# Cross attention and a mixture of experts on one core: the logits ahead of the output product, two maxima behind the sums, the reciprocal widened by GpSimd, late statistics of the residual in the expert stage

### Which function is being tuned?

```python
# B=64 batches, S=128 tokens, D=128, 77 keys, 16 heads of 8; 32 experts of 64, top 4
def attention(xn, ctx, prob, mask):                 # xn = layernorm(x)
    q, k, v = split(xn @ wq + bq), split(ctx @ wk + bk), split(ctx @ wv + bv)
    logits = einsum('bhqd,bhkd->bhqk', q, k) / sqrt(8) + (1 - mask)[:, None] * -1e9
    attn = softmax(logits) * prob[:, None]
    return merge(einsum('bhqk,bhkd->bhqd', attn, v)) @ wo + bo

x = x + tanh(g_xattn) * attention(layernorm(x), ctx, prob, mask)
xt = layernorm(x)                                   # its statistics: those of the residual
gates = sigmoid(xt @ expert_sel.T)                  # the best 4 of 32 are kept, the others are 0
scores = relu(einsum('nd,edf->nef', xt, keys)) * gate_full[:, :, None]
x = x + tanh(g_ffn) * einsum('nef,efv->nv', scores, values)
```

### Which lines change?

On TensorE the logits of batch t come ahead of the output product of batch t-3. On VectorE the first two maxima of batch t come right behind the sums of t-1, and the reciprocal and the sum of the residual behind them. The widening of the reciprocal from 16 heads to 128 columns moves from ScalarE to GpSimd, where it is a product with ones. The statistics of the residual are taken in attention only for batches 0 to 24; those of 25 to 40 and 41 to 63 are taken in the second halves of the first two expert groups (two, then three a block), and the reciprocal root of the last cut, now 24 to 63, is taken in the third group instead of the first.

```diff
@@ -49,9 +49,9 @@
 X_CUTS = [0, 4, 8, 16, 28, 44, 64]
 FILL = 3
 MID = 7
-FIRST = 20
+FIRST = 24
 SHARE = 5
-NORM_CUTS = [0, 8, 16, 44, 84, 128]
+NORM_CUTS = [0, 8, 16, 44, 88, 128]
 STRIP = 4 * DH
 CTX_COLS = KREM + KMAIN + P
 KWIDE = KEYS + KREM
@@ -444,13 +444,13 @@
                         pe.wait_ge(magn_ready, 3)
                         pe.matmul(ps[:, bank_d, 3 * P:3 * P + 3], ones[:], magn[:], start=True, stop=True).then_inc(magn_shared, 1)
                     project_qk(t + 1, q, (slot + 1) % RING4, used4(1))
+                if batch(t):
+                    logits()
                 if batch(t - 3):
                     pe.wait_ge(oT_ready, t - 2)
                     pe.wait_ge(gated_w, 3)
                     after(pe, vremm_ready, min(t - 1, B) if isinstance(t, int) else t - 1)
                     pe.matmul(ps[:, bank_v, HALF * STRIP + P:HALF * STRIP + 2 * P], oT[:], wo_g[:], start=True, stop=True).then_inc(r_done, 1)
-                if batch(t):
-                    logits()
                 if batch(t - 1):
                     turn_d(t - 1, q)
                     project_v(t - 1, (slot - 1) % RING4)
@@ -654,10 +654,6 @@
                     after(act, qk_done, min(t + 1, B) if isinstance(t, int) else t + 1)
                     cols = slice(0 if batch(t + 2) else P, 2 * P if batch(t - 2) else P)
                     act.copy(ct[:, p, cols], ps[:, bank_c, 2 * P + cols.start:2 * P + cols.stop]).then_inc(ct_copied, 1)
-                if batch(t - 1):
-                    act.wait_ge(rsum_ready, t)
-                    after(act, ct_done, t + 3)
-                    act.copy(rexp[:], rsum[:, q, :, None].broadcast_to([P, H, DH])).then_inc(rexp_ready, 1)
                 if batch(t):
                     after(act, rsum_ready, t - 1)
                     after(act, w_ready, t - 1)
@@ -717,8 +713,6 @@
                             copy_g(i + 1)
                     if group(i + 2):
                         if f == 11:
-                            if isinstance(i, int) and i == FIRST // TILES - 3:
-                                act.wait_ge(norm_ready[4], 1)
                             normed(i + 2)
 
             def extra(t):
@@ -747,6 +741,7 @@
             act.wait_ge(x1_ready, B)
             for i in range(3):
                 body(i, i % 2)
+            act.wait_ge(norm_ready[4], 1)
             with act.Fori(1, GROUPS // 2 - 2) as k:
                 body(k * 2 + 1, 1)
                 body(k * 2 + 2, 0)
@@ -844,16 +839,21 @@
                 if batch(t - 1):
                     dve.wait_ge(exp_done[1], t)
                     dve.tensor_reduce(sums[:, q, HALF:H], heads_of(soft[:, q, HALF * KEYS:H * KEYS]), AX.X, ALU.add).then_inc(sumb_ready, 1)
+                if isinstance(t, int) and t == SHARE:
+                    dve.wait_ge(magn_shared, 1)
+                    dve.wait_ge(q_ready, t + 2)
+                    dve.tensor_scalar(magn_all[:], ps[:, bank_d, 3 * P:3 * P + 3], 1.0, None, ALU.mult).then_inc(magn_read, 1)
+                if batch(t):
+                    for r in range(2):
+                        dve.wait_ge(lg_done[r], t + 1)
+                        dve.tensor_reduce(negmax[:, p, 4 * r:4 * r + 4],
+                                          heads_of(ps[:, bank_lg[r], 0:4 * KEYS]),
+                                          AX.X, ALU.max, negate=True).then_inc(max_ready[r], 1)
+                if batch(t - 1):
                     dve.wait_ge(sumb_ready, t)
                     dve.wait_ge(exp_done[0], t)
                     after(dve, rexp_ready, t - 2)
                     dve.reciprocal(rsum[:, q, :], sums[:, q, :]).then_inc(rsum_ready, 1)
-                if batch(t - 4):
-                    token_stats2(t - 4)
-                if isinstance(t, int) and t == SHARE:
-                    dve.wait_ge(magn_shared, 1)
-                    dve.wait_ge(q_ready, t + 2)
-                    dve.tensor_scalar(magn_all[:], ps[:, bank_d, 3 * P:3 * P + 3], 1.0, None, ALU.mult).then_inc(magn_read, 1)
                 if batch(t - 3):
                     b = bass.ds(t - 3, 1)
                     dve.wait_ge(r_done, t - 2)
@@ -861,11 +861,6 @@
                     dve.tensor_tensor(x_all[:, b, :].rearrange("p o d -> p (o d)"), ps[:, bank_v, HALF * STRIP + P:HALF * STRIP + 2 * P], xb[:, q, :],
                                       ALU.add).then_inc(x1_ready, 1)
                 if batch(t):
-                    for r in range(2):
-                        dve.wait_ge(lg_done[r], t + 1)
-                        dve.tensor_reduce(negmax[:, p, 4 * r:4 * r + 4],
-                                          heads_of(ps[:, bank_lg[r], 0:4 * KEYS]),
-                                          AX.X, ALU.max, negate=True).then_inc(max_ready[r], 1)
                     for r in range(2, 4):
                         dve.wait_ge(lg_done[r], t + 1)
                         dve.tensor_reduce(negmax[:, p, 4 * r:4 * r + 4],
@@ -1009,17 +1004,22 @@
                     hidden(i, f)
                     if f == 10 and group(i - 1):
                         residual(i - 1, 1 - p, uses)
-                    if isinstance(i, int) and i == 0 and f == 9:
-                        dve.wait_ge(bn2_ready, B)
-                        variance(4)
-                    if isinstance(i, int) and i == 0 and f == 11:
-                        root_guess(4)
-                        root_better(4, 0)
-                    if isinstance(i, int) and i == 0 and f == 12:
-                        root_better(4, 1)
-                    if isinstance(i, int) and i == 0 and f == 13:
-                        root_better(4, 2)
-                        offsets(4, 13)
+                    if isinstance(i, int) and i < 2 and f >= BLOCKS // 2:
+                        first = FIRST + 1 + i * BLOCKS + (2 + i) * (f - BLOCKS // 2)
+                        for u in range(first, min(first + 2 + i, B)):
+                            token_stats2(u)
+                    if isinstance(i, int) and i == 2:
+                        if f == 8:
+                            dve.wait_ge(bn2_ready, B)
+                            variance(4)
+                        if f == 11:
+                            root_guess(4)
+                            root_better(4, 0)
+                        if f == 12:
+                            root_better(4, 1)
+                        if f == 13:
+                            root_better(4, 2)
+                            offsets(4, 13)
                     if group(i + 1):
                         if f == 0:
                             low_x(i + 1, 1 - p)
@@ -1056,6 +1056,8 @@
                     dve.wait_ge(late_in, 16)
                     magnitude(1, values_raw[:])
                     magnitude(2, selT)
+                if 3 <= t < FILL * UNROLL:
+                    token_stats2(t - 3)
                 if t == 3:
                     dve.wait_ge(x_in[4], 16)
                 if 3 <= t < 7:
@@ -1076,10 +1078,12 @@
                     gates_more(0)
                     gates_rank(0)
                     gates_kept(0)
-                if t == B + 2:
-                    token_stats2(B - 1)
-
-            steps(dve, step, extra, early=lambda i, j: late_stats(i * UNROLL + j + 36))
+
+            def early_stats(i, j):
+                token_stats2(i * UNROLL + j - 3)
+                late_stats(i * UNROLL + j + 36)
+
+            steps(dve, step, extra, early=early_stats)
             body(0, 0, 0)
             body(1, 1, 0)
             body(2, 0, 0)
@@ -1127,6 +1131,11 @@
                     pool.tensor_tensor(kblk[:, q].rearrange("p (c e) k -> p c e k", e=2), free_dims(kT[:, q, :], (0, 2), (KREM, 2), (1, KEYS)),
                                        headmask[:].rearrange("p (c e) -> p c e", e=2)[:, :, :, None].broadcast_to([P, 2, 2, KEYS]),
                                        ALU.mult).then_inc(kblk_ready, 1)
+                if batch(t - 1):
+                    pool.wait_ge(rsum_ready, t)
+                    pool.tensor_tensor(rexp[:], rsum[:, q, :, None].broadcast_to([P, H, DH]), ones[:].rearrange("p (h d) -> p h d", d=DH),
+                                       ALU.mult).then_inc(rexp_ready, 1)
+                if batch(t + 1):
                     pool.tensor_scalar(mask16[:, q, :], mask_in[:, q, :], -1.0, MASK_SCALE,
                                        ALU.add, ALU.mult).then_inc(mask16_ready, 1)
                 if batch(t - 2):
```

### Where does the old version spend its time?

How to read it: one execution, slowest core, us unless ns; L and a number is a source line. 1 busy time by engine, 2 the same in 40 slices (tenths; PEclk the granted TensorE clock), 3 DMA queues, 4 the chain that set the end, 5 groups by cost and what they waited for, 6 DMA issues and landing times.

```text
span 752.7 us, 22462 instructions
## 1 busy us (share of the span) xinstructions
PE 714.9 (95%) x6014; PEld 436.6 (58%) x6014; DVE 605.6 (80%) x1525; ACT 543.8 (72%) x1929; POOL 585.4 (78%) x873
## 2 busy tenths in 40 slices
PE   8898999999999999999759899999999999999997
PEld 6575777776777777777524344444444444444443
DVE  4999999999899999999749776666776766777653
ACT  4798999999999999999624556565555556555553
POOL 2768987888987878787726788888888888888885
PEclk9999999999999999999969999999999999999999
DMA  9421222222222222222058698878899878889983
GB/s 354 134 62 51 67 64 70 57 70 57 64 67 65 63 68 59 70 57 66 7 120 196 144 219 210 196 196 202 203 221 216 209 189 200 200 200 227 221 199 91
DMA packets 69681, 102.18 MB, mean 136 GB/s; under 512 B 16896, under 2 KB 52096, under 8 KB 69120
## 3 DMA queue, kind: packets, MB, share of 16 engines
q1 hardware_dynamic: 68192, 94.55, 51.5%
q10 hardware_dynamic: 1440, 7.03, 2.3%
HBM read 96.31 MB, written 5.24 MB: 135 GB/s over the span
## 4 chain that ended last, share of the span: by engine, by line
PE 67%; DVE 14%; ACT 10%; issue 6%; POOL 1%; DVEq 1%; ACTq 0%; POOLq 0%
PE ps L520 7%; PE ps L522 7%; PE ps L521 7%; PE ps L536 7%; PE ps L537 7%; PE ps L538 7%; ACT soft L625 5%; PE ps L436 3%; PE ps L359 3%; DVE negmax L866 2%; PE ps L414 2%; PE ps L393 2%; DVE sums L846 2%; PE ps L371 2%; DVE negmax L871 2%
## 5 line engine op out<-in xcount | busy, mean ns | idle before, releaser
L1156 POOL TENSOR_TENSOR hid_lo<-hid,hid_hi 128x512 f16<-128x512 f32 x256 | 293.0, 1158 | 76.8 <-ACT hid_hi L699 67.6
L699 ACT CAST hid_hi<-hid 128x512 f16<-128x512 f32 x256 | 156.6, 617 | 163.1 <-DVE hid L998 162.9
L998 DVE SCALAR_TENSOR_TENSOR hid<-ps,gates_wide 128x512 f32<-128x512 f32 x256 | 176.0, 688 | 109.4 <-PE ps L522 73.5
L625 ACT ACTIVATE soft<-ps,negmax 128x77 f32<-128x77 f32 x512 | 158.2, 336 | 9.7 <-DVE negmax L866 8.1
L1106 POOL TENSOR_TENSOR wmain<-soft,prob_g 128x512 f32<-128x512 f32 x64 | 76.0, 1187 | 59.7 <-ACT soft L625 56.8
L625 ACT ACTIVATION_READ_ACCUMULATOR soft<-ps,negmax 128x1 f32 x512 | 111.3, 217 | 0.0
L522 PE MATMUL ps<-x_hi,keys_lo 128*128 128x512 f16 x256 | 98.5, 385 | 0.0
L521 PE MATMUL ps<-x_lo,keys_hi 128*128 128x512 f16 x256 | 98.5, 385 | 0.0
L520 PE MATMUL ps<-x_hi,keys_hi 128*128 128x512 f16 x256 | 98.4, 384 | 0.0
L536 PE MATMUL ps<-hid_hi,values_hi 128*128 128x512 f16 x256 | 97.5, 381 | 0.7 <-ACT hid_hi L699 0.5
L537 PE MATMUL ps<-hid_hi,values_lo 128*128 128x512 f16 x256 | 97.5, 381 | 0.0
(11 more groups left out here) (155 smaller groups left out, 1534.2 us busy)
## 6 DMA issues: line engine op xcount, KB each, us to landing
gates_wide<-gates_dram SPq DMA_DIRECT2D x256, 256.0 KB, 7.5
mask_in<-in_mask SPq DMA_DIRECT2D x64, 128.0 KB, 2.1
ctxT<-in_ctx SPq DMA_DIRECT2D x64, 102.5 KB, 2.0
probT<-in_fsideT SPq DMA_DIRECT2D x64, 64.0 KB, 1.9
out<-keys_raw SPq DMA_DIRECT2D x16, 256.0 KB, 8.0
prob_g<-in_fside SPq DMA_DIRECT2D x64, 38.5 KB, 1.8
x_all<-in_x ACTq DMA_DIRECT2D x1, 1280.0 KB, 18.2
keys_raw<-in_keys ACTq DMA_DIRECT2D x1, 1024.0 KB, 10.9
```

The costliest lines, as they stand in the source:

```text
L625: v = act.activation(soft[:, p, h * KEYS:(h + 1) * KEYS], ps[:, bank_lg[r], (h - 4 * r) * KEYS:(h - 4 * r + 1) * KEYS], ACT.Exp, bias=negm ...
L699: act.copy(hid_hi[:, f % RING, :], hid[:, f % LAG, :]).then_inc(hhi_ready, 1)
L998: dve.scalar_tensor_tensor(hid[:, f % LAG, :], ps[:, bank_u[f % UP], :], 0.0, gates_wide[:, f, :], ALU.max, ALU.mult).then_inc(hid_ready, 1)
L1156: pool.tensor_tensor(hid_lo[:, f % RING, :], hid[:, f % LAG, :], hid_hi[:, f % RING, :], ALU.subtract).then_inc(hlo_ready, 1)
```

### How long did it take before?

| | |
|---|---|
| time, median of 3 runs | 753.45 us (752.29 to 755.06) |
| the profiled execution, its own time | 754.58 us |
| span of the profiled execution | 752.7 us |
| TensorE matmuls busy | 714.9 us (95%) |
| VectorE busy | 605.6 us (80%) |
| ScalarE busy | 543.8 us (72%) |
| GpSimd busy | 585.4 us (78%) |
| chain that ended last | TensorE 67%, VectorE 14%, ScalarE 10%, issue 6% |

### Did it help?

The kernel now needs 2.0% more time.

| | before | changed |
|---|---|---|
| time, median of 4 runs | 753.88 us | 769.79 us (765.30 to 772.04) |
| ratio | | 1.020, 95% interval 1.0177 to 1.0223 |
| span of the profiled execution | 752.7 us | 768.3 us |
| first expert matmul of TensorE starts at | 381.9 us | 397.1 us |
| from there to the end of the span | 370.8 us | 371.2 us |

15.2 of the 15.6 us that the span grew by lie ahead of the first expert matmul: the loss is one of the attention stage, and the expert stage kept its length. Over the 28 batches of the second loop, from value projection to value projection, the kernel before took 149.0 us (204.0 to 353.1) and the changed one 156.8 us (212.4 to 369.2). That is 5.32 us a batch on average before, three batches of 5.28 and then one of 5.46, and 5.60 in every batch after.

The account below looks back on a forecast made before the run. TensorE was taken to set the attention batch at about 5.3 us. Minus 7.5 us there and plus 1.5 us in the expert stage made minus 6 us: 747.5 us, range 741.0 to 754.0.

Parts of the forecast that it names:

- What bounds the attention stage: Attention stage: TensorE sets the batch time of about 5.3 us, as its pieces follow each other.
- The hidden wait: TensorE, output product: logits put in front hide its wait for VectorE's oT, 0.2 us a batch at most.
- The wait that comes back: TensorE, value projection: waits for the residual sum, ready 2.35 us after the logits start, where TensorE arrives after 2.2.
- The sum itself: Attention stage, net gain: 0.1 to 0.15 us a batch, times 60, minus 7.5 us.
- Relief of ScalarE and VectorE: Attention stage: ScalarE loses the widening (0.42 us), VectorE a statistic (0.26 us) from batch 28 on; only TensorE's wait is winnable.
- GpSimd: Attention stage: GpSimd gains the widening as a 128x128 product of about 0.46 us and stays under 5 us a batch.
- The expert stage: First three expert groups: late statistics about 1 us too much for VectorE, square-root chain moved at equal cost; plus 1.5 us.
- The other side: Value projection's wait exceeds the hidden one (0.3 against 0.2 us), statistics stall TensorE, its clock falls: 757 us; slower 0.13.

### Why the prediction of a faster kernel was wrong

The kernel became 2.0% slower (769.8 against 753.9 us), with a range given of 741 to 754 us. The main cause: TensorE's value projection waits until VectorE has added the output product to the residual, since both products lie in one PSUM bank, though in different columns. The change put two maxima and a reciprocal ahead of this sum, and the maxima themselves wait for the logits that TensorE has just made. That closes a loop of 5.60 us a batch, from the logits over two maxima, reciprocal, sum, value projection and TensorE's list behind it back to the logits, where a batch took 5.32 us on average. With the output product in another bank and this one wait taken out, all else as changed, the kernel took 744.4 us; with the other bank and the wait left in, 768.4 us.

- What bounds the attention stage. The prediction said that TensorE sets the batch time, as its pieces follow each other. That was one path of several. The chain of before runs through TensorE alone at 202 to 213 us, through ScalarE alone at 225 to 239 us and over VectorE, from the maxima to the input of the output product, at 240.8 to 244.6 us, each time at about 5.28 us a batch. And TensorE looked full because two matmuls behind a gate are drawn longer (0.49 us instead of 0.22), with little idle time shown.
- The hidden wait. The logits ahead of the output product were to hide TensorE's wait of about 0.2 us. This step held: with the changed order the output product takes 0.22 us wherever the chain runs over it, and to put it back in front of the logits, with all else as changed, made the kernel slower yet, 780.9 us and 5.86 us a batch.
- The wait that comes back. The prediction named it, the value projection behind the residual sum, and gave it 0.15 us: sum at 2.35 us after the start of the logits, TensorE there at 2.2. This is the step that failed, by size. The value projection could go on after 2.33 us (243.68 to 246.01), so 2.35 came out, but partly by luck: the sum took 0.16 us of the chain and not 0.3, and 0.14 us of hand-over back to TensorE had not been counted. TensorE was there after 1.97 us (245.65) and not after 2.2, a figure whose pieces the forecast doesn't list. That makes a wait of 0.36 us. And the projection's two matmuls, started anew, take 0.46 instead of 0.22 us, a term that the forecast didn't have at all. The output product of before had shown it: its 0.49 against 0.26 us was hardly idle time (the chain shows 0.01 to 0.03 us ahead of it) but this same restart, booked as a gain where it went and not as a cost where it came back. So 0.60 us came for the 0.27 that went, plus 0.33; measured is plus 0.32 us in three batches of four and plus 0.28 on average.
- The sum itself. By the prediction's own figures, 0.2 us hidden less 0.15 that come back are 0.05 us a batch and not the 0.1 to 0.15 it counted; times 60 that is 3 us and not 7.5.
- Where the loss lies. The profiled executions reach the expert stage at 381.9 us before and 397.1 us after, 15.2 us apart. In the 44 batches of the two loops the changed kernel lost 12.2 us, around the peeled steps 28 to 31 (written out between the loops) it lost 1.7 us, and the rest lies in the first and last steps.
- Relief of ScalarE and VectorE. The prediction took it as worth nothing by itself, and that nearly held: with both old orders and the moved widening and late statistics the kernel took 754.7 us, 1.0005 times before (0.9980 to 1.0029). The statistic and the reciprocal stand at the place of VectorE's list that the loop over the output product doesn't run through. ScalarE's own list was a path of the same length, and relieving it gave 0.03 us a batch.
- GpSimd. The widening was put at 0.46 us and took 0.41, and in the loops GpSimd had time for it (1.00 us idle in the batch shown). It is no part of the main loss. But in the peeled steps 28 to 31, where GpSimd also makes roots and offsets, the widening stands in the chain at 0.37 us a step. The five batches around these steps took 30.5 to 30.8 us in every kernel with the widening there and 29.0 before. The prediction had no such term; that the widening is the cause is read from the chain and was not tested by itself.
- The expert stage. Plus 1.5 us was forecast. From the first expert matmul to the end it was 370.8 us before and 371.2 after, and 368.7 to 372.2 in the seven kernels with the late statistics, so the term is too small to be told from this spread. The calculation of the root moved from the first group to the third at about the same price (18.82 and 18.71 us of TensorE in 22), and the statistics of the second group, taken up to 448 us, cost TensorE nothing: it was full through 434 to 456 us.
- The other side. The way to a slower kernel had been named with the right wait, at 0.3 us, and with 757 us and a chance of 0.13. Its 0.3 us came near the 0.36 measured, but its time was too low for the same reason, the missing restart, and the other half of it, statistics that stall TensorE, did not come.

The Trainium skill, page "Perfetto Trace Analysis", section "Optimizing Tensor Performance", Matmuls, advises that independent matmul groups rotate through different PSUM banks so that the other engines' reading of one overlaps the next group's matmuls. The runs agree, once the needless wait goes as well: with separate banks the kernel took 744.4 us without it and 768.4 us with it. The Trainium skill, page "PSUM — Partial Sum Buffer", section "PSUM bank collisions raise a hardware error", says to guard PSUM by bank and quadrant and not by address, which is what the kernel's wait does for the shared bank; no run here took that guard away while the bank was shared.

### What carries over to other kernels?

In a software pipeline over several engines, don't add up the work of each engine: follow one loop from an instruction back to the same instruction of the next batch, through every wait, and put the change into it. What is put between a just-released input and an output that the releasing engine waits for lengthens the loop, though not always by its whole duration: with the 0.24 us reciprocal taken out, a batch became 0.10 us shorter. Relief outside the loop brings next to nothing (0.03 us a batch here). Take the batch time as a mean over many batches, and look at peeled steps by themselves, as another engine can be the one that holds them. Count for each wait on TensorE the matmuls behind it at their drawn-out length (here 0.46 instead of 0.22 us for two), even where the wait itself is near zero; and ask first whether a wait is there for data or only for a shared PSUM bank.

### What was new about the hardware?

Two 128x128 float32 matmuls, one behind the other, take 0.22 us in the chain when they follow others without a gate, and 0.46 to 0.49 us behind a semaphore that has only just come. It was so at the output product before the change (0.49) and at the value projection after it (0.46), and also with one maximum ahead of the sum, where the idle time shown in front of the projection was 0.7 us in 150. The timeline of the changed kernel splits the 0.24 us, as far as modelled ends allow: the output product, without a gate, is drawn 0.39 us long and starts 0.16 us before the matmuls ahead of it end; the value projection, behind the gate, is drawn 0.46 us long and overlaps nothing. So most of the difference is lost overlap, and about 0.07 us is a longer first matmul. No run varied the weight load by itself.
